# A feed-forward whose inner layer is turned by transposing transfers, its down projection in quarters among the gate and up blocks

## The chip, the cores and the metric

One core of one Trainium2 chip runs the kernel as one program. The metric is the device time of one execution in microseconds; of the kernel before, three executions were timed. Lower is better.

## The reference

One transformer block in float32 on 8 sequences of 512 rows with 512 features. A cross attention over a context of 120 rows (16 heads of 32) comes first, then a feed-forward with quantised activations and ternary weights; both add to their input. The feed-forward is the part that the change touches:

```python
def _weight_quant(w):
    scale = 1.0 / jnp.clip(jnp.mean(jnp.abs(w)), 1e-05)
    return jnp.clip(jnp.round(w * scale), -1.0, 1.0) / scale

def _act_quant(x):
    scale = 127.0 / jnp.clip(jnp.max(jnp.abs(x), axis=-1, keepdims=True), 1e-05)
    return jnp.clip(jnp.round(x * scale), -128.0, 127.0) / scale

def _bitlinear(x, w):
    return jnp.einsum('bsi,oi->bso', _act_quant(x), _weight_quant(w))

gate = jax.nn.silu(_bitlinear(x, w_gate))     # 512 -> 2048
up = _bitlinear(x, w_up)                      # 512 -> 2048
return _bitlinear(gate * up, w_down)          # 2048 -> 512
```

The inner layer gate * up has 2048 columns per row. Its scale is the largest absolute value of the whole row, so nothing of a row can be quantised before all of its 2048 values are there.

## The kernel before, in words

The 4096 rows are 32 tiles of 128 rows (NS = 32). The attention runs first, in 32 slots; its results go to memory tile by tile (x1 with the tile's scale, and xq, the quantised and turned input of the feed-forward in bfloat16), while the weights are made ternary. The ternary weights (w_tern) then stay in SBUF.

The feed-forward goes over the tiles in steps. Each engine has its own list of instructions, written out by hand in its block of the program, and the engines meet only at semaphores; `over_tiles` calls each engine's `step(t)` for the first and last tiles one by one and for those between in a hardware loop of four. Step t works on two tiles at once: TensorE makes the gate and up blocks of tile t + 1 and ends tile t.

For one tile, in order:

- `gate_up` (L739, L741): four blocks u of 512 inner columns. Each is four gate and four up matmuls, into banks GB[u % 2] and UB[u % 2]. A block may start when the silu and the product of the block two before it have emptied its banks (waits on gate_out and hid_out).
- `silu` on ScalarE (L932) makes gate from the gate bank; `hidden` on VectorE (L1190, L1193) multiplies it with the up bank into hid (float32) and takes the block's largest absolute value.
- `hidden_scale` on VectorE: five small operations give the row scale hq (L1207) and s_y.
- `round_hid` on ScalarE (L939): two halves of 1024 columns are scaled and rounded in place by adding a large constant, which leaves the integer in the low 16 bits of each float32.
- `turn_hid` on TensorE (L752): eight 128x128 transposes per half, reading those low 16 bits as float16, into bank HB[half]; between the gate and up blocks of the next tile.
- `turned_hid` on ScalarE (L946): each turned half goes from its bank to hid_t as bfloat16.
- `down` on TensorE (L763): sixteen matmuls, with 128 rows of hid_t as weights, into bank YB[t % 2], after the last gate and up block of the step.
- `finish` on VectorE (L1217) scales and adds x1; SP stores the result (`store_y`, L357) and loads the tile two ahead (`load_tile`, L349, L351).

In step 0 the last tiles of the attention are still finished (`rounded`, `turned_xq`, `normalised` on ScalarE at L862, L869, L856; `turn_xq` on TensorE at L658), in between the feed-forward's own work.

## Time and profile before

| | |
|---|---|
| median of 3 executions | 856.5 us (855.02 to 858.27) |
| the profiled execution | 855.99 us, its span 854.3 us |
| TensorE matmuls busy | 806.3 us, 94% of the span |
| VectorE, ScalarE, GpSimd busy | 582.3, 481.5, 201.7 us (68%, 56%, 24%) |
| mean granted TensorE clock | 0.988 |
| gate, up and down matmuls, busy | 195.0, 195.0 and 115.7 us |
| moved between memory and SBUF | 95.87 MB, 112 GB/s |

The attention takes the first 460 us or so and the feed-forward the rest. Busy time is the union of an engine's instructions; matmuls overlap each other, so that their mean duration (379 to 381 ns) is longer than the distance from one start to the next, and the starts in the timeline tell what one costs. In a timeline row the bracket at the end gives the engine's idle time before the instruction and what ended it.

### The profile page before, as it was taken

The page shows a single profiled execution, that of the slowest core. Times are in us where ns is not written, and L with a number is a line of the kernel's source. Part 1 is how long each engine was busy: PE and PEld are TensorE (multiplying, and loading weights), DVE is VectorE, ACT ScalarE, POOL GpSimd, SP SyncE. Part 2 cuts the span into 40 slices and gives each one's busy share as a digit, 9 for nine tenths or more (in the row PEclk, how much of TensorE's full clock was granted, in tenths as well). Part 3 has the DMA queues.
Part 4 walks back from the last instruction along what each step waited for, and adds up shares of the span by engine and source line. Part 5 has one row for each costly group of instructions (what it writes and reads, how often), then busy time and mean ns, then how long its engine had stood idle before and what let it go on. Part 6 is the DMA issues. An engine that isn't in the chain of part 4 may idle for free.

```text
span 854.3 us, 13964 instructions
## 1 busy us (share of the span) xinstructions
PE 806.3 (94%) x4642; PEld 448.2 (52%) x4642; DVE 582.3 (68%) x1206; ACT 481.5 (56%) x651; POOL 201.7 (24%) x320
## 2 busy tenths in 40 slices
PE   3788998999999999999997999999999999999997
PEld 3655655565555556655553444444454445444443
DVE  6378877787877778786666666666666666666663
ACT  2244354656656565565546386666666666666664
POOL 5433443444344444441223100000000000000000
PEclk9989999999999999999999999999999999999999
DMA  9353723344453534435457322111122111111110
GB/s 326 150 197 150 253 62 128 101 141 128 125 150 103 160 116 136 121 107 157 161 172 253 97 93 62 63 50 47 57 61 61 61 61 61 61 61 48 46 62 37
DMA packets 48372, 95.87 MB, mean 112 GB/s; under 512 B 5455, under 2 KB 14671, under 8 KB 48327
## 3 DMA queue, kind: packets, MB, share of 16 engines
q1 hardware_dynamic: 46560, 92.20, 33.2%
q10 hardware_dynamic: 1767, 3.10, 1.1%
q8 instruction: 25, 0.41, 0.2%
q14 instruction: 20, 0.16, 0.1%
HBM read 68.00 MB, written 27.28 MB: 112 GB/s over the span
## 4 chain that ended last, share of the span: by engine, by line
PE 80%; DVE 10%; DMA 5%; issue 2%; ACT 1%; POOL 1%; SPq 1%; ACTq 0%
PE bank L739 13%; PE bank L741 13%; PE bank L763 13%; PE bank L668 12%; PE bank L602 10%; DVE part L1050 7%; PE bank L643 3%; PE bank L752 3%; DMA w_abs<-in_w_all 3%; PE bank L616 3%; PE bank L650 3%; PE bank L633 3%; DMA x_in<-in_x 2%; DVE w_sums L1115 1%; PE bank L620 1%
## 5 line engine op out<-in xcount | busy, mean ns | idle before, releaser
L739 PE MATMUL bank<-w_tern,xq_b 128*128 128x512 bf16 x512 | 195.0, 381 | 0.5 <-DVE hid L1190 0.5
L741 PE MATMUL bank<-w_tern,xq_b 128*128 128x512 bf16 x512 | 195.0, 381 | 0.0
L1190 DVE TENSOR_TENSOR hid<-bank,gate 128x512 f32<-128x512 f32 x128 | 88.5, 692 | 110.9 <-ACT gate L932 108.6
L932 ACT ACTIVATE gate<-bank,s_gu 128x512 f32<-128x512 f32 x128 | 87.6, 685 | 61.8 <-PE bank L741 57.6
L763 PE MATMUL bank<-w_tern,hid_t 128*128 128x512 bf16 x512 | 115.7, 379 | 2.0 <-ACT hid_t L946 1.4
L668 PE MATMUL bank<-wo_sb,att_t 128*128 128x512 f32 x256 | 116.6, 599 | 0.0
L939 ACT ACTIVATE hid<-hid,consts,hq 128x1024 f32<-128x1024 f32 x64 | 75.9, 1234 | 71.1 <-DVE hq L1207 71.1
L1193 DVE TENSOR_REDUCE hmax<-hid 128x1 f32<-128x512 f32 x128 | 87.8, 686 | 4.4
L1050 DVE TRANSPOSE_TENSOR_REDUCE part<-bank 128x16 f32<-128x512 f32 x128 | 80.3, 684 | 13.3 <-PE bank L620 13.3
L556 POOL TENSOR_TENSOR s_gu<-x_b,w_mean 128x2 f32<-128x2 f32 x32 | 6.3, 197 | 325.2 <-DMA x_b<-x_d 325.2
L763 PEld LDWEIGHTS bank<-w_tern,hid_t 128*128 128x128 bf16 x512 | 49.9, 98 | 62.3 <-issue 5.8
L739 PEld LDWEIGHTS bank<-w_tern,xq_b 128*128 128x128 bf16 x512 | 50.3, 98 | 55.9 <-issue 3.2
L741 PEld LDWEIGHTS bank<-w_tern,xq_b 128*128 128x128 bf16 x512 | 50.3, 98 | 53.6 <-issue 1.7
L668 PEld LDWEIGHTS bank<-wo_sb,att_t 128*128 128x128 f32 x256 | 46.4, 190 | 47.4 <-issue 46.8
L946 ACT ACTIVATE hid_t<-bank,consts 128x1024 bf16<-128x1024 f16 x64 | 70.7, 1107 | 0.0
L849 ACT ACTIVATE probs<-bank 128x512 f32<-128x512 f32 x128 | 65.7, 605 | 3.2 <-PE bank L633 3.2
L474 POOL TENSOR_TENSOR spread<-mm,near 128x512 fp32r<-128x512 f32 x32 | 33.6, 1051 | 131.8 <-DVE mm L1062 80.9
L856 ACT ACTIVATE z<-x,nmr,rstd 128x512 f32<-128x512 f32 x32 | 26.1, 816 | 58.6 <-POOL nmr L486 58.6
L458 POOL TENSOR_SCALAR x_in<-x_in,mv,rstd 128x512 f32<-128x512 f32 x28 | 58.3, 2082 | 2.9
L827 ACT ACTIVATE xn_hi<-bank 128x512 fp32r<-128x512 f32 x32 | 19.1, 597 | 70.0 <-PE bank L582 70.0
L1090 DVE TENSOR_TENSOR x<-bank,x_res 128x512 f32<-128x512 f32 x32 | 22.1, 692 | 40.7 <-PE bank L668 40.7
L834 ACT ACTIVATE k_hi<-bank,bk_sb 128x120 fp32r<-128x120 f32 x32 | 11.6, 361 | 57.7 <-PE bank L592 57.7
(106 smaller groups left out, 1279.6 us busy)
## 6 DMA issues: line engine op xcount, KB each, us to landing
w_abs<-in_w_all SPq DMA_DIRECT2D x24, 512.0 KB, 5.9
w_raw<-in_w_all SPq DMA_DIRECT2D x24, 512.0 KB, 5.0
x_d<-x SPq DMA_DIRECT2D x32, 256.5 KB, 3.0
x_b<-x_d SPq DMA_DIRECT2D x32, 256.5 KB, 2.7
x_in<-in_x SPq DMA_DIRECT2D x32, 256.0 KB, 4.2
x_res<-in_x SPq DMA_DIRECT2D x32, 256.0 KB, 3.9
out_y<-y_out SPq DMA_DIRECT2D x32, 256.0 KB, 2.0
w_d<-w_t SPq DMA_DIRECT2D x24, 256.0 KB, 5.2
```

Source lines behind the costliest of these rows:

```text
L602: mm_ = nc.tensor.matmul(where[:], w_part[:, c, m * P:(m + 1) * P], x_part[b % 2][:, c, :], start=(k == 0 and c == 0), stop=(k == 2 and c ...
L668: mm_ = nc.tensor.matmul(where[:], att_t[:, b % 2, m, j * P:(j + 1) * P], wo_sb[:, m, :], start=(m == 0), stop=(m == G - 1))
L739: nc.tensor.matmul(gates[:], xq_b[:, four, c, :], w_tern[:, unit_place(u), c, :], start=(c == 0), stop=(c == KC - 1))
L741: mm_ = nc.tensor.matmul(ups[:], xq_b[:, four, c, :], w_tern[:, unit_place(FU + u), c, :], start=(c == 0), stop=(c == KC - 1))
L763: mm_ = nc.tensor.matmul(YB[two][:], hid_t[:, two, f, :], w_tern[:, unit_place(2 * FU + f // KC), f % KC, :], start=(f == 0), stop=(f == F ...
L849: nc.scalar.activation(probs[:, hl, :], SC[hl][:], ACT.Exp).then_inc(probs_out, 1)
L932: nc.scalar.activation(gate[:, u % 2, :], (where or GB[u % 2])[:], ACT.Silu, scale=s_gu[:, four, 0:1])\
L939: nc.scalar.activation(hid[:, two, cols], hid[:, two, cols], ACT.Identity, scale=hq[:, two:two + 1], bias=consts[:, 3:4]).then_inc(hid_rou ...
L946: nc.scalar.activation(hid_t[:, two, 8 * half:8 * half + 8, :].rearrange("p f n -> p (f n)"), HB[half][:].bitcast(F16), ACT.Identity, bias ...
L1050: nc.vector.tensor_reduce(part[:, hl * 16:(hl + 1) * 16], SC[hl][:].rearrange("p (j r) -> p j r", r=32), AX_X, ALU.max, apply_transpose=Tr ...
L1190: nc.vector.tensor_tensor(hid[:, two, cols], (where or UB[u % 2])[:], gate[:, u % 2, :], ALU.mult)\
L1193: nc.vector.tensor_reduce(hmax4[:, two, u:u + 1], hid[:, two, cols], AX_X, ALU.max, apply_absolute_value=True).then_inc(hid_max, 1)
```

## The change

The rounded inner layer is cast to bfloat16 in SBUF on ScalarE (`cast_hid`, into the new tile hid_q), and SP sends each half of 128x1024 through a transposing transfer into hid_t, which has four buffers instead of two (`turn_hid` is now SP's). TensorE's transposes, their two banks and the evictions on ScalarE are gone. The constant of the rounding is now the plain one, and the cast subtracts it again.

The down projection of a tile starts one step later: step t makes the gate and up blocks of tile t + 1 and the down projection of tile t - 1, a quarter (four matmuls) behind each block. `finish`, `store_y` follow one step later as well. On ScalarE a step begins with the silu of the next tile, and each half is rounded and cast behind a silu. Four tiles instead of two are written out at either end, and on SP the stores of the attention's last tiles stand around the first two transfers. gate and y_out move to the room of x_in, and hid_t takes more of the room it had.

```diff
 def over_tiles(eng, step):
 
-    for t in (0, 1):
+    for t in range(4):
         step(Lin(t))
-    with eng.Fori(0, (NS - 4) // 4) as i:
+    with eng.Fori(0, (NS - 8) // 4) as i:
         for k in range(4):
-            step(Lin(2 + k, 4, i))
-    for t in (NS - 2, NS - 1):
+            step(Lin(4 + k, 4, i))
+    for t in range(NS - 4, NS):
         step(Lin(t))
...
-        hid_t, at = place("hid_t", [P, 2, F // P, P], BF16, region_t)
-        gate, at = place("gate", [P, 2, 512], F32, at)
+        hid_t, at = place("hid_t", [P, 4, F // P, P], BF16, region_t)
+        assert at <= cursor[0]
+
+        wo_sb = sb("wo_sb", [P, KC, D])
+        region_x = cursor[0]
+        x_in = sb("x_in", [P, 4, D])
+        gate, at = place("gate", [P, 2, 512], F32, region_x)
         y_out, at = place("y_out", [P, 2, D], F32, at)
         assert at <= cursor[0]
-
-        wo_sb = sb("wo_sb", [P, KC, D])
-        x_in = sb("x_in", [P, 4, D])
+        hid_q = sb("hid_q", [P, 2, F], BF16)
...
-            for t in range(28, NS):
+            for t in (28, 29):
                 store_x1(t)
                 store_xq(t)
+            store_x1(30)
+
+            def turn_hid(t, half, four, two):
+                if t > 3:
+                    done = held(sp, t - 3)
+                    sp.wait_ge(y_done, 1)
+                    sp.wait_ge(y_done, done)
+                done = held(sp, t * 2 + half + 1)
+                sp.wait_ge(hid_cast, 1)
+                sp.wait_ge(hid_cast, done)
+                sp.dma_start_transpose(hid_t[:, four, 8 * half:8 * half + 8, :],
+                                       hid_q[:, two, half * (F // 2):(half + 1) * (F // 2)])\
+                    .then_inc(hid_t_in[four][half], 16)
 
             def step(t):
-                if not t.a and t.c == 1:
+                if not t.a and t.c == 2:
                     for k in range(4):
                         sp.wait_ge(x1_stored[k], 16 * NS // 4)
                     for k in range(2):
                         sp.wait_ge(xq_stored[k], 16 * NS // 2)
-                if t.a or t.c > 0:
-                    store_y(t - 1, (t.c + 1) % 2)
-                if t.a:
+                if t.a or t.c > 1:
+                    store_y(t - 2, t.c % 2)
+                if t.a or 2 <= t.c < NS - 2:
 
                     load_tile(t + 2, (t.c + 2) % 4)
+                for half in range(2):
+                    turn_hid(t, half, t.c % 4, t.c % 2)
+                if not t.a and t.c == 0:
+                    store_x1(31)
+                    store_xq(30)
+                    store_xq(31)
 
             over_tiles(sp, step)
+            store_y(Lin(NS - 2), NS % 2)
             store_y(Lin(NS - 1), (NS - 1) % 2)
...
-            def turn_hid(t, half, two):
-                pe.wait_ge(hid_rounded, count(t * 2 + half + 1))
-                if t * 2 + half - 1 > 0:
-                    pe.wait_ge(hid_t_out, count(t * 2 + half - 1))
-                halves = hid[:, two, :].bitcast(F16)
-                for k in range(8):
-                    f = 8 * half + k
-                    mm_ = nc.tensor.transpose(HB[half][:, k * 64:(k + 1) * 64].bitcast(F16),
-                                              halves[:, 2 * f * P:2 * (f + 1) * P:2], ident16[:])
-                mm_.then_inc(hid_turned, 1)
-
-            def down(t, two):
-                pe.wait_ge(hid_t_out, count(t * 2 + 2))
-                if t - 1 > 0:
+            def down(t, quarter, four, two):
+                if quarter % 2 == 0:
+                    pe.wait_ge(hid_t_in[four][quarter // 2], count(((t - four) // 4) * 16 + 16))
+                if quarter == 0 and t - 1 > 0:
                     pe.wait_ge(y_out_s, count(t - 1))
-                for f in range(F // P):
-                    if not t.a and t.c == 0 and f % KC == 0:
-                        pe.wait_ge(w_tern_in[2 * FU + f // KC], 16)
-                    mm_ = nc.tensor.matmul(YB[two][:], hid_t[:, two, f, :],
-                                           w_tern[:, unit_place(2 * FU + f // KC), f % KC, :],
-                                           start=(f == 0), stop=(f == F // P - 1))
-                mm_.then_inc(y_done, 1)
+                if not t.a and t.c == 0:
+                    pe.wait_ge(w_tern_in[2 * FU + quarter], 16)
+                for c in range(KC):
+                    mm_ = nc.tensor.matmul(YB[two][:], hid_t[:, four, quarter * KC + c, :],
+                                           w_tern[:, unit_place(2 * FU + quarter), c, :],
+                                           start=(quarter == 0 and c == 0), stop=(quarter == 3 and c == KC - 1))
+                if quarter == 3:
+                    mm_.then_inc(y_done, 1)
...
             def step(t):
                 peeled = None if t.a else t.c
-                more = peeled != NS - 1
                 nxt = (t.c + 1) % 4
+                if peeled == 1:
+                    pe.wait_ge(att_out, NS)
+                if peeled == 2:
+                    pe.wait_ge(xq_out, NS)
                 for u in range(FU):
-                    if more:
+                    if peeled != NS - 1:
                         gate_up(t + 1, u, nxt)
-                    if u in (1, 2):
-                        if peeled == 0:
-                            pe.wait_ge(x1_out, 30 + u)
-                        turn_hid(t, u - 1, t.c % 2)
-                    if peeled == 0 and u != 2:
+                    if peeled != 0:
+                        down(t - 1, u, (t.c + 3) % 4, (t.c + 1) % 2)
+                    elif u != 2:
                         pe.wait_ge(xq_out, 28 + (u + 1) // 2)
                         turn_xq(28 + (u + 1) // 2)
                 if peeled == 0:
-                    pe.wait_ge(att_out, NS)
-                if peeled == 1:
-                    pe.wait_ge(xq_out, NS)
-                down(t, t.c % 2)
-                if peeled == 0:
                     pe.wait_ge(xq_out, 31)
                     turn_xq(31)
 
             over_tiles(pe, step)
+            for u in range(FU):
+                down(Lin(NS - 1), u, (NS - 1) % 4, (NS - 1) % 2)
...
-            def round_hid(t, two):
-                act.wait_ge(h_step, count(t * 5 + 4))
-                for half in range(2):
-                    cols = slice(half * (F // 2), (half + 1) * (F // 2))
-                    nc.scalar.activation(hid[:, two, cols], hid[:, two, cols], ACT.Identity,
-                                         scale=hq[:, two:two + 1], bias=consts[:, 3:4]).then_inc(hid_rounded, 1)
-
-            def turned_hid(t, half, two):
-                act.wait_ge(hid_turned, count(t * 2 + half + 1))
-                if t - 1 > 0:
-                    act.wait_ge(y_done, count(t - 1))
-                nc.scalar.activation(hid_t[:, two, 8 * half:8 * half + 8, :].rearrange("p f n -> p (f n)"),
-                                     HB[half][:].bitcast(F16), ACT.Identity, bias=consts[:, 1:2]).then_inc(hid_t_out, 1)
+            def round_hid(t, half, two):
+                if half == 0:
+                    act.wait_ge(h_step, count(t * 5 + 4))
+                cols = slice(half * (F // 2), (half + 1) * (F // 2))
+                nc.scalar.activation(hid[:, two, cols], hid[:, two, cols], ACT.Identity,
+                                     scale=hq[:, two:two + 1], bias=consts[:, 5:6]).then_inc(hid_rounded, 1)
+
+            def cast_hid(t, half, four, two):
+                act.wait_ge(hid_rounded, count(t * 2 + half + 1))
+                if t > 1:
+                    act.wait_ge(hid_t_in[(four + 2) % 4][half], count(((t - 2 - (four + 2) % 4) // 4) * 16 + 16))
+                cols = slice(half * (F // 2), (half + 1) * (F // 2))
+                nc.scalar.activation(hid_q[:, two, cols], hid[:, two, cols], ACT.Identity,
+                                     bias=consts[:, 2:3]).then_inc(hid_cast, 1)
...
-                round_hid(t, two)
+                if more:
+                    silu(t + 1, 0, nxt)
                 if first:
                     rounded(29)
-                if more:
-                    silu(t + 1, 0, nxt)
+                round_hid(t, 0, two)
+                cast_hid(t, 0, t.c % 4, two)
                 if first:
                     turned_xq(28)
                     normalised(30)
                 if more:
                     silu(t + 1, 1, nxt)
-                turned_hid(t, 0, two)
+                round_hid(t, 1, two)
+                cast_hid(t, 1, t.c % 4, two)
                 if first:
                     turned_xq(29)
                     normalised(31)
                     rounded(30)
                 if more:
                     silu(t + 1, 2, nxt)
-                turned_hid(t, 1, two)
...
-                        dve.wait_ge(hid_turned, count((t - 1) * 2))
+                        dve.wait_ge(hid_cast, count((t - 1) * 2))
...
-                finish(t, t.c % 4, t.c % 2)
+                if t.a or t.c > 0:
+                    finish(t - 1, (t.c + 3) % 4, (t.c + 1) % 2)
 
             over_tiles(dve, step)
+            finish(Lin(NS - 1), (NS - 1) % 4, (NS - 1) % 2)
```

TensorE, before: in step 1 of the feed-forward (the later steps are alike), from one set of transposes (bank<-ident,hid) past one gate and up block to the down projection (bank<-w_tern,hid_t).

```order
L752 MATMUL bank<-ident_93,hid 128x128 [waits hid_t_out,hid_rounded]
L752 MATMUL bank<-ident_93,hid 128x128 x7
L739 MATMUL bank<-w_tern,xq_b 128x512 [waits hid_out,gate_out]
L741 MATMUL bank<-w_tern,xq_b 128x512
...
L763 MATMUL bank<-w_tern,hid_t 128x512 [waits hid_t_out,xq_out]
L763 MATMUL bank<-w_tern,hid_t 128x512 x15
```

The same place in the new order (here in step 2), over three blocks:

```order
L777 MATMUL bank<-w_tern,hid_t 128x512 [waits hid_t_in10]
L777 MATMUL bank<-w_tern,hid_t 128x512 x3
L763 MATMUL bank<-w_tern,xq_b 128x512 [waits hid_out,gate_out]
L765 MATMUL bank<-w_tern,xq_b 128x512
...
L777 MATMUL bank<-w_tern,hid_t 128x512 x4
L763 MATMUL bank<-w_tern,xq_b 128x512 [waits hid_out,gate_out]
L765 MATMUL bank<-w_tern,xq_b 128x512
...
L777 MATMUL bank<-w_tern,hid_t 128x512 [waits hid_t_in11]
L777 MATMUL bank<-w_tern,hid_t 128x512 x3
```

The transposes are gone; four down matmuls stand behind each block, those of quarters 0 and 2 with a wait for a landed half (hid_t_in).

ScalarE, before: step 0, from the first tile's rounding (hid<-hid) on; gate is a silu, z and xq belong to the attention's last tiles.

```order
L939 ACTIVATE hid<-hid,consts,hq 128x1024 [waits h_step]
L939 ACTIVATE hid<-hid,consts,hq 128x1024
L862 ACTIVATE z<-z,consts,rq 128x512 [waits z_step]
L932 ACTIVATE gate<-bank,s_gu 128x512 [waits hid_out,s_gu_out,gu_done]
L869 ACTIVATE xq<-bank,consts 128x512 [waits xq_stored0,xq_turned]
L856 ACTIVATE z<-x_74,nmr_111,rstd_110 128x512 [waits xq_turned,rstd2_step]
L932 ACTIVATE gate<-bank,s_gu 128x512 [waits hid_out,gu_done]
L946 ACTIVATE hid_t<-bank,consts 128x1024 [waits hid_turned]
L869 ACTIVATE xq<-bank,consts 128x512 [waits xq_stored1,xq_turned]
```

And in the new order, from the first silu of that step on:

```order
L945 ACTIVATE gate<-bank,s_gu 128x512 [waits hid_out,s_gu_out,gu_done]
L875 ACTIVATE z<-z,consts,rq 128x512 [waits z_step]
L952 ACTIVATE hid<-hid,consts,hq 128x1024 [waits h_step]
L960 ACTIVATE hid_q<-hid,consts 128x1024 [waits hid_rounded]
L882 ACTIVATE xq<-bank,consts 128x512 [waits xq_stored0,xq_turned]
L869 ACTIVATE z<-x_75,nmr_112,rstd_111 128x512 [waits xq_turned,rstd2_step]
L945 ACTIVATE gate<-bank,s_gu 128x512 [waits hid_out,gu_done]
L952 ACTIVATE hid<-hid,consts,hq 128x1024
L960 ACTIVATE hid_q<-hid,consts 128x1024 [waits hid_rounded]
```

The silu has moved ahead of the rounding, which is split in two, each half with its cast (hid_q) behind it.

SP, in the new order: from the attention's last stores into steps 0 to 2.

```order
L346 DMA x_d<-x_75 128x513 [waits z_step]
L439 DMA_TRANSPOSE hid_t<-hid_q 128x8x128 [waits hid_cast] x2
L346 DMA x_d<-x_75 128x513 [waits z_step]
L350 DMA xq_d<-xq 128x512 [waits xq_out] x2
L439 DMA_TRANSPOSE hid_t<-hid_q 128x8x128 [waits hid_cast] x2
L361 DMA out_y<-y_out 128x512 [waits xq_stored0,xq_stored1,x1_stored3,y_out_s,x1_stored2,x1_stored1,x1_stored0]
L353 DMA xq_b<-xq_d 128x512
L355 DMA x_b<-x_d 128x513
L439 DMA_TRANSPOSE hid_t<-hid_q 128x8x128 [waits hid_cast] x2
L361 DMA out_y<-y_out 128x512 [waits y_out_s]
L353 DMA xq_b<-xq_d 128x512
L355 DMA x_b<-x_d 128x513
```

The transposing transfers stand one pair per step behind the stores and loads, and each waits for its cast.

## Rows read from the trace of the kernel before

**Rows 1.** Page, heading: span and instructions.

```profile
span 854.3 us, 13964 instructions
```

**Rows 2.** Busy us per engine (and instructions) from 540.00 to 765.20 us; granted clock, transfers.

```profile
540.00:765.20 225.20, 225.20 (x1282) 111.79 (x1281) 142.57 (x281) 141.05 (x161) 3.94 (x20) 1.00 0.18 58
```

**Rows 3.** Timeline of one tile, TensorE: start, us, engine, line, operation.

```profile
606.78 0.38 PE L739 MATMUL bank<-w_tern,xq_b 128*128 128x512 bf16 x1
...
610.02 0.38 PE L741 MATMUL bank<-w_tern,xq_b 128*128 128x512 bf16 x1
...
610.24 0.61 PE L752 MATMUL bank<-ident,hid 128*128 128x128 f16 x8
...
610.68 0.38 PE L739 MATMUL bank<-w_tern,xq_b 128*128 128x512 bf16 x1
...
614.59 3.62 PE L763 MATMUL bank<-w_tern,hid_t 128*128 128x512 bf16 x16
...
618.04 0.38 PE L739 MATMUL bank<-w_tern,xq_b 128*128 128x512 bf16 x1
```

**Rows 4.** Timeline, start of the feed-forward, ScalarE and TensorE.

```profile
490.33 2.36 ACT L939 ACTIVATE hid<-hid,consts,hq 128x1024 f32<-128x1024 f32 x2
...
492.59 0.80 ACT L862 ACTIVATE z<-z,consts,rq 128x512 f32<-128x512 f32 x1
...
493.75 0.69 ACT L932 ACTIVATE gate<-bank,s_gu 128x512 f32<-128x512 f32 x1 [0.36 <-PE bank L741]
...
502.11 0.71 ACT L869 ACTIVATE xq<-bank,consts 128x512 bf16<-128x512 f16 x1
...
504.73 0.38 PE L739 MATMUL bank<-w_tern,xq_b 128*128 128x512 bf16 x1
```

**Rows 5.** Timeline, end of the span: last up matmul, last sum.

```profile
839.43 0.38 PE L741 MATMUL bank<-w_tern,xq_b 128*128 128x512 bf16 x1
...
851.00 0.75 DVE L1217 SCALAR_TENSOR_TENSOR y_out<-bank,s_y,x_b 128x512 f32<-128x512 f32 x1 [6.94 <-PE bank L763]
```

**Rows 6.** Groups of ScalarE by shape: busy us, mean ns of one | idle before.

```profile
L939 ACT ACTIVATE hid<-hid,consts,hq 128x1024 f32<-128x1024 f32 x64 | 75.9, 1234 | 71.1 <-DVE hq L1207 71.1
...
L946 ACT ACTIVATE hid_t<-bank,consts 128x1024 bf16<-128x1024 f16 x64 | 70.7, 1107 | 0.0
...
L883 ACT ACTIVATE w_t<-w_raw,consts 128x1024 bf16<-128x1024 f32 x24 | 27.6, 1149 | 0.8
```

**Rows 7.** Timeline of the same tile, hand-offs after its last up matmul.

```profile
614.78 0.69 ACT L932 ACTIVATE gate<-bank,s_gu 128x512 f32<-128x512 f32 x1 [0.48 <-PE bank L741]
...
615.50 0.69 DVE L1190 TENSOR_TENSOR hid<-bank,gate 128x512 f32<-128x512 f32 x1 [0.76 <-ACT gate L932]
...
617.84 1.24 ACT L939 ACTIVATE hid<-hid,consts,hq 128x1024 f32<-128x1024 f32 x1 [2.37 <-DVE hq L1207]
```

**Rows 8.** Timeline, issues on SP in one tile.

```profile
608.12 0.36 SPq L357 DMA_DIRECT2D out_y<-y_out  x1
...
609.20 0.33 SPq L351 DMA_DIRECT2D x_b<-x_d  x1
```

**Rows 9.** Transfers from 520 to 820 us: queue (packets, MB, share); issues (KB, us to landing).

```profile
q1 hardware_dynamic: 11399, 17.33, 18.3%
...
out_y<-y_out SPq DMA_DIRECT2D x26, 256.0 KB, 2.0
```

**Rows 10.** Issues of the whole span: KB each, median us to landing.

```profile
x_in<-in_x SPq DMA_DIRECT2D x32, 256.0 KB, 4.2
...
ctx_sb<-in_ctx_t SPq DMA_DIRECT2D x8, 240.0 KB, 4.7
```

**Rows 11.** Timeline, TensorE after a pause in the hand-over to the feed-forward.

```profile
468.89 1.93 PE L650 MATMUL bank<-probs,ones 120*32 120x512 f32 x8 [4.40 <-ACT xq L869]
...
470.76 0.61 PE L739 MATMUL bank<-w_tern,xq_b 128*128 128x512 bf16 x1
...
474.08 0.38 PE L739 MATMUL bank<-w_tern,xq_b 128*128 128x512 bf16 x1
```

More of the change, by code:

```diff
@@ L235, in build @@
         hq = sb("hq", [P, 2])
-        s_y = sb("s_y", [P, 2])
+        s_y = sb("s_y", [P, 4])
         bank = [stack.enter_context(nc.psum_tensor(f"bank{i}", [P, 512], F32)) for i in range(8)]
         SC, PJ, OX, PV, DEN = bank[0:4], bank[4], bank[5], bank[6], bank[7]
-        GB, UB, HB, YB = bank[0:2], bank[2:4], bank[4:6], bank[6:8]
+        GB, UB, YB = bank[0:2], bank[2:4], bank[6:8]
         x1_d = nc.dram_tensor("x1_d", [NS, P, X1W], F32)
@@ L264, in build @@
         x1_b_in = [sem(f"x1_b_in{k}") for k in range(4)]
+        hid_t_in = [[sem(f"hid_t_in{k}{half}") for half in range(2)] for k in range(4)]
         y_stored = [sem(f"y_stored{k}") for k in range(2)]
@@ L269, in build @@
         pv_done, o_proj, xq_turned, w_sum = sem("pv_done"), sem("o_proj"), sem("xq_turned"), sem("w_sum")
-        gu_done, hid_turned, y_done = sem("gu_done"), sem("hid_turned"), sem("y_done")
+        gu_done, y_done = sem("gu_done"), sem("y_done")
         wq_hi_out, xn_hi_out, q_hi_out, k_hi_out = sem("wq_hi_out"), sem("xn_hi_out"), sem("q_hi_out"), sem("k_hi_out")
@@ L274, in build @@
         w_round, w_t_out, w_abs_act = sem("w_round"), sem("w_t_out"), sem("w_abs_act")
-        gate_out, hid_rounded, hid_t_out = sem("gate_out"), sem("hid_rounded"), sem("hid_t_out")
+        gate_out, hid_rounded, hid_cast = sem("gate_out"), sem("hid_rounded"), sem("hid_cast")
         ln1_step, xn_first = sem("ln1_step"), sem("xn_first")
@@ L1208, in hidden_scale @@
                     .then_inc(h_step, 1)
-                nc.vector.tensor_scalar(s_y[:, c], hcl[:, c], w_mean[:, 2:3], 1.0 / 127.0, ALU.mult, ALU.mult)\
+                nc.vector.tensor_scalar(s_y[:, four:four + 1], hcl[:, c], w_mean[:, 2:3], 1.0 / 127.0, ALU.mult, ALU.mult)\
                     .then_inc(h_step, 1)
@@ L1216, in finish @@
                     dve.wait_ge(y_stored[two], count(((t - two) // 2) * 16))
-                nc.vector.scalar_tensor_tensor(out=y_out[:, two, :], in0=YB[two][:], scalar=s_y[:, two:two + 1],
+                nc.vector.scalar_tensor_tensor(out=y_out[:, two, :], in0=YB[two][:], scalar=s_y[:, four:four + 1],
                                                in1=x1_b[:, four, 0:D], op0=ALU.mult, op1=ALU.add)\
```

## The prediction

> **What bounds the kernel now.** I read the span first [rows 1]: 854.3 us inside an execution of 855.99 us, so 1.7 us lie around the span; this execution is 0.5 us under the median of the three runs, 856.5 us. Then the busy time of the feed-forward in its steady part [rows 2]: in 225.2 us TensorE is busy for 225.20 us at a granted clock of 1.00, while ScalarE has 141.05 us and VectorE 142.57 us, 63% each. The timeline of one tile [rows 3] says what TensorE's time consists of. A tile goes from the gate matmul at 606.78 us to the one at 618.04 us: 11.26 us, and 225.2 us are 20 of them. The sixteen down matmuls take from 614.59 to 618.04 us, 0.2156 us each. There are 48 matmuls of that size per tile, 10.35 us (10.344 us in what follows). The rest is the turning: from the last up matmul before it (610.02) to the next gate matmul (610.68) pass 0.66 us where one slot would be 0.2155 us, so eight transposes cost 0.445 us and two sets 0.89 us. 10.34 + 0.89 = 11.23 us: there is practically no gap. TensorE is the bound here, and the transposes are the only thing on it that isn't arithmetic.
>
> **What the change takes away.** Steps 1 to 30 of the feed-forward lose both sets of transposes: 11.26 to 10.344 us, if nothing else becomes late. Before, from the start of step 1 (504.73 us [rows 4]) to the start of the very last up matmul (839.43 us [rows 5]) pass 334.70 us. After, the same stretch is 29 steps of 10.344 us, then in step 30 three blocks with their quarters (3 x 2.586 us) and seven slots of the fourth: 309.24 us. **Gain 25.5 us.** What hides under TensorE, and what that cover has to hold:
>
> ScalarE: the two evictions of turned halves (1.107 us) become two casts. Their form isn't in the feed-forward of before, but the weights' sign pass has the same 128x1024 float32 to bfloat16 in SBUF: 1.149 us [rows 6]. Bounds: 1.107 (the eviction) and 1.234 us (the float32 rounding); I take 1.149. ScalarE then works 7.05 + 0.08 = 7.13 of 10.34 us. Order matters more. A silu starts 0.41 us after its last up matmul (614.37, one slot before 614.59, to 614.78), the rounding 3.47 us after the tile's last one (617.84) [rows 3, 7]. Count from the start of a step: its first silu is due at 1.92 us and ends at 2.6; the rounding of the tile before could start at 2.39, so it starts at 2.6; rounding, cast: 5.0; second silu (due 4.51) to 5.7; rounding, cast: 8.05; third silu (due 7.09) to 8.75; the product on VectorE (0.69 us) to 9.45. The gate block that waits for this starts at 10.34 us. So **0.9 us to spare**, and cost 0; without that cover each microsecond over it costs half a microsecond per tile, since the chain spans two tiles.
>
> SP and the transfers: half 0 may be sent at 5.0 us and is wanted at 12.07 us (one step and one gate/up block later), half 1 at 8.05 for 17.24 us: 7.0 and 9.2 us to spare. On SP, three plain issues stand ahead, 0.54 us apart from 608.12 us on [rows 8]. They start when the sum of the tile two before is finished, at about 3.3 us of the step, and end by 5.0 us, so the turning waits for nothing there; the loads of the tile two ahead go out at 4 instead of 2 us, and with landings like that of the sum's store, 2.0 us [rows 9], they are there more than 3 us before use.
>
> The turning transfer itself stands nowhere in the trace. Lower bound: a plain 256 KB transfer in this stage lands in 2.0 us and holds SP for 0.36 us [rows 8, 9]. Upper bound: if a half is written in runs of 128 elements (256 bytes) it is 1024 packets; 11,399 packets took 18.3% of 16 engines in 300 us [rows 9], that is 77 ns each, so a half would fill the 16 engines for 4.9 us. Between: the context loads, 480-byte runs, land in 4.7 us where x tiles of 256 KB in 2 KB runs take 4.2 us [rows 10], so 384 packets more cost 0.5 us, 1.3 ns each; 896 more than a plain transfer give 2.0 + 1.2 = 3.2 us. I take 3.2 us, since that row is a difference of run length alone: hidden under the 7.0 us.
>
> The Trainium skill (page "DMA: Bandwidth & Descriptors", section "Latency and other measured facts") gives transposing transfers an effective 261 GB/s; as an estimate that makes 1.0 us of data time per half, inside the two bounds, and would leave the sum as it is.
>
> **What it adds at the ends.** Start: in step 0 ScalarE is the bound. Before, the tile's two roundings (2.36 us from 490.33) and a rounding of z (0.80 us) ran while ScalarE still waited for the first gate/up block, and from its silu at 493.75 to the end of the xq eviction (502.11 + 0.71) it was busy for 9.07 us nearly without a gap [rows 4]. The new order puts these roundings behind that silu: 9.07 + 2.36 + 0.80 + 2 x 0.04 = 12.3 us, so the eviction ends at 506.1 and, with the last turn of xq between, step 1 starts at 506.4 instead of 504.73 us. The down projection of tile 0 that filled TensorE there before now stands in step 1, so nothing covers it: **loss 1.7 us** (0 if the roundings overlap better, 4 if the waits add up). In that stretch TensorE stands idle for several microseconds. After such a pause of 4.40 us the next gate/up block ran 470.76 to 474.08 us, 3.32 instead of 1.72 us, at the lower of the clock's two levels [rows 11]: **loss 1.6 us** (0 to 3.2).
>
> End: before, the last up matmul starts at 839.43, the last sum at 851.00, and 3.3 us later the span ends [rows 5]: 14.87 us. After, from that matmul: rounding at 3.47, cast ready at 5.9, transfer landed at 9.1; second half cast at 8.25, landed at 11.45. TensorE finished the tile before at about 4.5 us and paused, so the first eight down matmuls run at 0.427 us to 12.5, the other eight at 0.2155 us to 14.25; the sum starts 0.2 us later, and 3.3 us make 17.75 us. **Loss 2.9 us** (1.2 with 2.0 us of landing and full clock, 5 with 4.9 us).
>
> Sum: 25.5 - 1.7 - 1.6 - 2.9 = 19.3 us; 855.99 - 19.3 = 836.7 us for the profiled execution, 837 us for the median of runs.
>
> **Rivals.** (A) *The transfer engines become the bound; slower.* Place: the wait for the turned half ahead of down quarters 0 and 2. Per tile two halves plus the other traffic, 18.3% of 11.26 = 2.06 us. It decides from 4.14 us per half on (2 x 4.14 + 2.06 = 10.34) and loses to before from 4.6 us. At the upper bound of 4.9 us a tile takes 11.9 us: 30 x 1.5 = 46 us above my forecast, 883 us. SP gives nearly the same point: 1.6 us of plain issues and two holds fill 10.34 us at 4.4 us per hold. For it: nothing in the trace shows such packets, and 77 ns is what packets cost here. Against: those 77 ns belong to packets of 1.5 KB on average, and the context loads put the price of more packets far lower.
>
> (B) *The blocks of 128 columns pass one after the other.* Then a half takes eight landings; with the 2.0 us of [rows 9] 16 us, a tile 33.6 us, and the kernel about 1535 us. Against it: the transposes on TensorE show how a pipelined row of blocks behaves, 0.056 us each. The Trainium skill speaks against this change here: page "VectorE: DVE Perf Modes", section "The three transpose paths", gives 390 ns for a 128x128 block on TensorE and 1309 ns by the transfers' crossbar. Taken as a rate, as an estimate, that would be 10.5 us a half, some 22.6 us a tile and about 1205 us; the trace doesn't agree with the first figure as a rate, 0.445 us for eight blocks [rows 3], so I read the second as a latency too.
>
> (C) *The slack on ScalarE is eaten*, by casts over 1.149 us, later hand-offs or landings that slow down the loads. If the chain is 1.8 us longer than I counted, 0.9 us per two tiles remain: 30 x 0.45 = 13 us, 850 us. For it: the chain has twelve hand-offs and I allowed each under 0.05 us. Against: it would need 0.15 us more in every one.
>
> That TensorE's time is saved to no end because it waits anyway is ruled out by [rows 2]: busy for all of 225.2 us.
>
> **How the numbers follow.** Forecast 0.80 (829 with the ends free and a fast landing, to 846 with both dear), C 0.07, A 0.09, B 0.04. About 0.5%, 4.3 us, is what a measurement of this kernel can tell from no change. Over 0.5% faster: the forecast and the milder part of C, 0.83; within: the harsher part of C and the edge of A, 0.05; slower: A beyond 4.6 us and B, 0.12. The range 829 to 850 us holds nearly all of the forecast and most of C, 0.80 or a little more.
>
> **What would show it.** Right: a steady tile of 10.34 us, TensorE without gaps from step 2 to step 30, casts near 1.15 us, the turning issues landing within 7 us, ScalarE's first step ending near 506 us, a last stretch near 18 us with matmuls at half pace. Wrong: idle time of TensorE ahead of down quarters whose releaser is a transfer (A, B), or ahead of gate blocks released by the product on VectorE (C).

## The result, and the profile after

Four executions of the changed kernel took 831.81 to 836.96 us, median 836.13 us; the kernel before, run beside them, had a median of 857.38 us. The ratio is 0.9729, with an interval of 0.9701 to 0.9756: faster by 21 us, where 837 us and a range of 829 to 850 us had been forecast. The profiled execution took 836.48 us, its span 834.7 us, 19.6 us less than [rows 1].

The page of the changed kernel, its heading, the busy times of the engines, and from the groups (busy us, mean ns of one, idle before) the two instructions that took the place of [rows 6], and the down matmuls:

```profile
span 834.7 us, 12917 instructions
...
PE 780.3 (93%) x4097; PEld 422.0 (51%) x4130; DVE 577.9 (69%) x1206; ACT 482.9 (58%) x651; POOL 200.9 (24%) x320
...
L777 PE MATMUL bank<-w_tern,hid_t 128*128 128x512 bf16 x499 | 130.1, 383 | 5.1 <-DMA hid_t<-hid_q 4.4
...
L960 ACT ACTIVATE hid_q<-hid,consts 128x1024 bf16<-128x1024 f32 x64 | 73.5, 1148 | 3.0
L952 ACT ACTIVATE hid<-hid,consts,hq 128x1024 f32<-128x1024 f32 x64 | 78.7, 1230 | 2.4 <-DVE hq L1222 2.4
```

The cast takes 1148 ns, the rounding 1230 ns as before. In the whole span TensorE waited 4.4 us for turned halves: that is one wait, at the end, as will be seen. A steady stretch, window of 240 us (columns as in [rows 2]):

```profile
540.00:780.00 240.00, 238.79 (x1091) 108.82 (x1112) 162.06 (x329) 164.11 (x186) 4.48 (x23) 1.00 0.47 113
```

There are more weight loads than matmuls in this row, 1112 against 1091, so some records of matmuls are missing; the list of waits has none of TensorE in this stretch. ScalarE's 164.11 us are 68%, and the transfers' share has gone from 0.18 to 0.47. One steady tile, from its timeline, answers to [rows 3, 7, 8]:

```profile
641.95 0.38 PE L763 MATMUL bank<-w_tern,xq_b 128*128 128x512 bf16 x1
...
643.68 1.03 PE L777 MATMUL bank<-w_tern,hid_t 128*128 128x512 bf16 x4
...
644.60 1.23 ACT L952 ACTIVATE hid<-hid,consts,hq 128x1024 f32<-128x1024 f32 x1
...
647.16 4.12 SPq L439 DMA_TRANSPOSE hid_t<-hid_q  x2
...
648.82 1.15 ACT L960 ACTIVATE hid_q<-hid,consts 128x1024 bf16<-128x1024 f32 x1
...
650.58 0.69 DVE L1205 TENSOR_TENSOR hid<-bank,gate 128x512 f32<-128x512 f32 x1 [1.48 <-ACT gate L945]
...
652.31 0.38 PE L763 MATMUL bank<-w_tern,xq_b 128*128 128x512 bf16 x1
```

From the tile's first gate matmul at 641.95 to the next at 652.31 us pass 10.36 us (10.344 forecast), with the four down matmuls of a quarter straight behind the last up matmul and no transposes. The chain that has to fit into it is there too: rounding at 2.65 us of the step (2.6 forecast), the first half cast and sent at 5.2, the second half's cast begun at 6.9. The last silu but one begins on ScalarE at 649.88, its product ends at 651.27, and the gate block that waits for it begins at 652.31: 1.04 us, of which the hand-over takes its part, where 0.9 us to spare had been counted.

The transfers from 520 to 800 us (columns as in [rows 9]) and, from the view of the tile hid_t, the issues and landings of its transfers (ns, and us):

```profile
q1 hardware_dynamic: 68688, 31.88, 47.4%
...
out_y<-y_out SPq DMA_DIRECT2D x27, 256.0 KB, 2.0
...
hid_t<-hid_q SPq DMA_TRANSPOSE x54, 3.2
```

```profile
L439 SPq DMA_TRANSPOSE hid_t<-hid_q x64: 1232/1237/1447, 504.1 to 825.3; - x64
...
DMA to landing us min/median/max: 3.0/3.1/3.9
```

An issue holds SP for 1.24 us, and a half lands 3.1 us later, for which 3.2 us had been taken. The packets answer the question on which rival A rested. Per tile there are 68,688 / (280 / 10.36) = 2542, before 11,399 / (300 / 11.26) = 428, so a half is 1057 packets: the guess of 1024 was right. But the 47.4% of 10.36 us are 4.91 us per tile and the 18.3% before 2.06 us, so a half takes 1.43 us of the sixteen engines, 22 ns per packet and not 77.

The start of the feed-forward, TensorE and ScalarE (answers to [rows 4, 11]):

```profile
494.71 0.69 ACT L945 ACTIVATE gate<-bank,s_gu 128x512 f32<-128x512 f32 x1 [3.33 <-PE bank L765]
...
499.04 0.61 PE L682 MATMUL bank<-ident,z 128*128 128x128 f16 x4 [2.42 <-ACT xq L882]
...
499.87 0.63 PE L765 MATMUL bank<-w_tern,xq_b 128*128 128x512 bf16 x1 [0.22 <-issue]
...
502.41 0.38 PE L765 MATMUL bank<-w_tern,xq_b 128*128 128x512 bf16 x1
...
506.30 0.68 ACT L882 ACTIVATE xq<-bank,consts 128x512 bf16<-128x512 f16 x1
507.04 0.40 PE L682 MATMUL bank<-ident,z 128*128 128x128 f16 x4 [1.95 <-ACT xq L882]
507.27 0.38 PE L763 MATMUL bank<-w_tern,xq_b 128*128 128x512 bf16 x1
```

Step 1 begins at 507.27 instead of 504.73 us, 2.54 us later. Of these, 0.96 us were there before step 0 could do anything: the same gate/up block started at 492.78 against 491.82 us, and the two profiled executions are already 0.85 us apart at 441 us, inside the attention. Step 0 itself is 1.58 us longer (1.7 forecast). ScalarE is the bound in it, after waiting 3.33 us ahead of its first silu. The matmuls after the pause did run at the lower level of the clock, 0.43 us apart from 499.87 to 502.41 us (granted clock 0.51), but inside step 0, where TensorE waits for ScalarE anyway; step 1 runs at full pace (1.00).

The end, from the last up matmul on (answers to [rows 5]):

```profile
816.99 0.38 PE L765 MATMUL bank<-w_tern,xq_b 128*128 128x512 bf16 x1
...
820.46 1.24 ACT L952 ACTIVATE hid<-hid,consts,hq 128x1024 f32<-128x1024 f32 x1 [2.37 <-DVE hq L1222]
...
822.98 3.54 SPq L439 DMA_TRANSPOSE hid_t<-hid_q  x2
...
826.07 5.31 PE L777 MATMUL bank<-w_tern,hid_t 128*128 128x512 bf16 x16 [4.39 <-DMA hid_t<-hid_q]
...
831.42 0.75 DVE L1232 SCALAR_TENSOR_TENSOR y_out<-bank,s_y,x_b 128x512 f32<-128x512 f32 x1 [8.95 <-PE bank L777]
```

Rounding 3.47 us after the last up matmul, the first half sent at 5.99 and landed at 9.08, sixteen matmuls mostly at the slower pace (granted clock 0.61 from 826.07 to 830.50 us) in 5.31 us, the sum, 3.3 us more: 17.71 us (17.75 forecast), where it was 14.87 us before. Between the two ends lie 507.27 to 816.99 us: 309.72 us (309.24 forecast) instead of 334.70. So 24.98 - 2.54 - 2.84 = 19.6 us.

### The profile page after: what moved, and what is told of

Its sections match the earlier page's. It is cut to its first block, busy times and chain, and to the rows that moved or that the text cites. A ratio compares the mean times of both kernels' runs of the same rounds, so it can differ in the third digit from the quotient of the medians.

```text
span 834.7 us, 12917 instructions
## 1 busy us (share of the span) xinstructions
PE 780.3 (93%) x4097; PEld 422.0 (51%) x4130; DVE 577.9 (69%) x1206; ACT 482.9 (58%) x651; POOL 200.9 (24%) x320
## 4 chain that ended last, share of the span: by engine, by line
PE 78%; DVE 11%; DMA 5%; ACT 3%; issue 2%; POOL 1%; SPq 0%; ACTq 0%
PE bank L765 13%; PE bank L777 13%; PE bank L692 13%; PE bank L763 12%; PE bank L626 10%; DVE part L1065 8%; PE bank L667 3%; PE bank L640 3%; DMA w_abs<-in_w_all 3%; PE bank L674 3%; PE bank L657 3%; DMA x_in<-in_x 2%; DVE w_sums L1130 1%; PE bank L652 1%; PE bank L644 1%
## 5 line engine op out<-in xcount | busy, mean ns | idle before, releaser
L765 PE MATMUL bank<-w_tern,xq_b 128*128 128x512 bf16 x512 | 195.8, 382 | 1.2 <-issue 0.2
L763 PE MATMUL bank<-w_tern,xq_b 128*128 128x512 bf16 x492 | 188.2, 383 | 0.0
L777 PE MATMUL bank<-w_tern,hid_t 128*128 128x512 bf16 x499 | 130.1, 383 | 5.1 <-DMA hid_t<-hid_q 4.4
L952 ACT ACTIVATE hid<-hid,consts,hq 128x1024 f32<-128x1024 f32 x64 | 78.7, 1230 | 2.4 <-DVE hq L1222 2.4
L960 ACT ACTIVATE hid_q<-hid,consts 128x1024 bf16<-128x1024 f32 x64 | 73.5, 1148 | 3.0
L692 PEld LDWEIGHTS bank<-wo_sb,att_t 128*128 128x128 f32 x256 | 46.4, 190 | 47.4 <-issue 46.8
L1042 DVE SCALAR_TENSOR_TENSOR q_lo<-bank,bq_sb,q_hi 128x512 fp32r<-128x512 f32 x32 | 24.0, 751 | 28.1 <-ACT q_hi L854 28.1
```

Of the source, the lines that this page charges most:

```text
L692: mm_ = nc.tensor.matmul(where[:], att_t[:, b % 2, m, j * P:(j + 1) * P], wo_sb[:, m, :], start=(m == 0), stop=(m == G - 1))
L763: nc.tensor.matmul(gates[:], xq_b[:, four, c, :], w_tern[:, unit_place(u), c, :], start=(c == 0), stop=(c == KC - 1))
L765: mm_ = nc.tensor.matmul(ups[:], xq_b[:, four, c, :], w_tern[:, unit_place(FU + u), c, :], start=(c == 0), stop=(c == KC - 1))
L777: mm_ = nc.tensor.matmul(YB[two][:], hid_t[:, four, quarter * KC + c, :], w_tern[:, unit_place(2 * FU + quarter), c, :], start=(quarter == ...
L952: nc.scalar.activation(hid[:, two, cols], hid[:, two, cols], ACT.Identity, scale=hq[:, two:two + 1], bias=consts[:, 5:6]).then_inc(hid_rou ...
L960: nc.scalar.activation(hid_q[:, two, cols], hid[:, two, cols], ACT.Identity, bias=consts[:, 2:3]).then_inc(hid_cast, 1)
```

## The experiments

Theory: in the steady part the gain is TensorE's time for transposes and nothing else, the new road through ScalarE and the transfers being covered; what is given back at both ends is the length of that road, uncovered. Rivals: some of the gain comes from the new order or the four buffers; the transfers are near their limit; ScalarE's slack is wide.

**The transposes put back on TensorE.** Two sets of eight, of a constant into the two banks that the change left free, with nothing waiting for them:

```diff
+                    if peeled != 0 and u in (1, 2):
+                        for k in range(8):
+                            nc.tensor.transpose(bank[3 + u][:, k * 64:(k + 1) * 64].bitcast(F16), ident16[:], ident16[:])
```

> The changed kernel with eight 128x128 transposes on TensorE (of a constant, result unused) put back behind the gate/up blocks 1 and 2 of each step; order, transfers and ScalarE as changed. Theory (the gain is TensorE time of the transposes): a tile goes from 10.36 to about 11.25 us, 30 steps give +26.7 us, about 863 us. Rival (the gain comes from the quarters and the later down projection, which fill waits): the transposes fit into waits and the time stays below 845 us.

Measured: 864.63 us, ratio to the kernel before 1.0066 (1.0045 to 1.0087), span 862.6 us; the tile from sum to sum 11.256 us, against 11.259 us before the change. Its steady stretch:

```profile
540.00:780.00 240.00, 240.00 (x1363) 119.05 (x1362) 148.18 (x297) 149.65 (x170) 4.08 (x21) 1.00 0.44 105
```

TensorE is busy throughout, 0.89 us per tile have come back and with them the whole gain of the steady part. Both ends still cost more than before: from the first turn of xq in step 0 to step 1 pass 12.76 us as in the changed kernel (11.18 before), and the end takes 16.6 us against 14.87 us before, so the whole is 0.7% slower than the kernel before. With the transposes in place, the order and the buffers are worth nothing in the steady part, where TensorE had no gaps that they could fill; what four buffers are worth beside two was not tried.

**The down projection whole, behind the four blocks.** This undoes the second part of the change:

```diff
-                    if peeled != 0:
-                        down(t - 1, u, (t.c + 3) % 4, (t.c + 1) % 2)
...
+                for u in range(FU):
+                    if peeled != 0:
+                        down(t - 1, u, (t.c + 3) % 4, (t.c + 1) % 2)
```

> The changed kernel with the four quarters of the down projection behind the four gate/up blocks of the step instead of one behind each. Theory (the quarters give ScalarE time for the roundings and casts between two silus): the second silu still ends at about 5.7 us of the step, but the fourth block wants its bank at 5.2 us, so TensorE waits about 1.3 us per tile, 30 x 1.3 = +39 us, about 875 us. Rival (only the removed transposes count, the place of the down matmuls is free): 836 us.

Measured: 874.29 us, ratio 1.0183 (1.0144 to 1.0221), tile 11.732 us. From the list of waits of 540 to 780 us (us in total, times, longest us):

```profile
PE bank L763 <- DVE hid L1206: 18.9, 20, 1.0
```

And in the timeline of one tile the first gate matmul of the fourth block:

```profile
643.41 0.38 PE L763 MATMUL bank<-w_tern,xq_b 128*128 128x512 bf16 x1 [0.98 <-DVE hid L1206]
```

Once per tile the fourth gate block waits for the product of the block two before it: the matmul ahead of it starts at 642.05 us, 1.36 us earlier, where one slot is 0.22 us, so 1.14 us are lost; the third block starts about a quarter of a microsecond late in the same way. Together that is the 1.37 us by which the tile is longer than the changed kernel's. With four blocks in a row, 1.72 us apart, the chain of silu, rounding, cast, silu on ScalarE cannot keep up, and the 3.45 us of down matmuls that would give it time come in one piece behind. In that form the transfers in place of transposes would have made the kernel slower by 1.8%; with this order of ScalarE's work, the gain needs the quarters between the blocks.

**Each half sent two and three times.** The copies go to spare room, with a wait of ScalarE before hid_q is written again:

```diff
+                if t.a or t.c >= 2:
+                    for k in range(2):
+                        sp.dma_start_transpose(dups[k][:, two, half],
+                                               hid_q[:, two, half * (F // 2):(half + 1) * (F // 2)])\
+                            .then_inc(dup_in[two][half], 16)
```

> The changed kernel that sends each half of tiles 2 to 31 once more, into room nobody reads. Theory (transfers are hidden with room to spare; a half costs the engines about 1.45 us and SP 1.24 us): per tile the engines work 4 x 1.45 + 2.06 = 7.9 us and SP 6.6 us of 10.36, so the middle stays and only the end may grow by up to 1 us: 836 to 838 us. Rival (transfers share what TensorE or ScalarE need, so that they cost in proportion): a visibly longer tile, 0.3 us each or +9 us.

> The same, each half sent three times in all. Theory by the engines' busy share: 6 x 1.45 + 2.06 = 10.8 us per tile, over 10.36, so the transfers become the bound: about +12 us, 848 us, with TensorE waiting for landed halves or for the loads. Rival by SP's hold alone: 6 x 1.24 + 1.6 = 9.0 us, still hidden, 836 to 839 us.

Measured: 836.31 us twice, 838.51 us three times; ratios 0.9731 (0.9705 to 0.9756) and 0.9767 (0.9751 to 0.9783), of which the second overlaps the changed kernel's own interval; the tile 10.362 and 10.363 us. Three times, the steady stretch and its transfers from 520 to 800 us:

```profile
540.00:780.00 240.00, 240.00 (x1114) 108.78 (x1113) 162.02 (x328) 164.24 (x186) 4.48 (x23) 1.00 1.01 215
```

```profile
q1 hardware_dynamic: 180261, 59.59, 101.5%
...
x_b<-x_d SPq DMA_DIRECT2D x27, 256.5 KB, 3.0
out_y<-y_out SPq DMA_DIRECT2D x27, 256.0 KB, 2.2
...
dup<-hid_q SPq DMA_TRANSPOSE x107, 3.4
hid_t<-hid_q SPq DMA_TRANSPOSE x54, 3.4
```

Six halves per tile are sent instead of two and land 0.2 us later; the share of the sixteen engines is 1.01, and TensorE still waits for none of them in this stretch. So I was wrong to read that share as a resource that runs out at 1: by it, six halves and the other traffic filled a tile (10.5 us of 10.36), and the kernel should have slowed down.

But not everything is on time any more. On SP the copies stand between the halves that are used, here in one steady tile:

```profile
649.44 2.71 SPq L447 DMA_TRANSPOSE dup<-hid_q  x2
...
652.38 1.24 SPq L442 DMA_TRANSPOSE hid_t<-hid_q  x1
```

The second half is issued 2.5 us after its cast ended (649.91 us), and from one store to the next (646.53 to 656.64 us) the issues follow one another in 10.1 us, where 9.0 us had been expected: SP's list is all but full. The 7.0 and 9.2 us that the prediction counted as spare for the two halves cover this in the middle, but not at the end, as the view of the tile hid_t shows for the whole execution (who waited, us and times; landings in us):

```profile
  PE bank L788: 5.3, 3
...
DMA to landing us min/median/max: 3.1/3.3/5.3
```

TensorE waits three times, the first time 1.80 us at 821.63 us for a half of tile 30, where the changed kernel waits once, and the stretch from the last up matmul on takes 18.95 instead of 17.71 us. So six halves per tile lie close to the edge, on SP at least; whether SP or the engines give way first was not tried.

**More work on ScalarE.** Behind each cast an operation of the same size, 128x1024 floats, whose result nobody reads:

```diff
+                if t.a or t.c >= 2:
+                    nc.scalar.activation(x_res[:, 2 * half:2 * half + 2, :], x_in_copy[:, 2 * half:2 * half + 2, :], ACT.Identity)
```

> The changed kernel with one more 128x1024 operation on ScalarE (about 1.2 us, result unused) behind each cast from tile 2 on. ScalarE's work grows from 7.1 to 9.5 us of a 10.36 us tile. Theory (a chain over two tiles with 0.9 us to spare): 2 x 1.2 - 0.9 = 1.5 us over two tiles, 0.75 us per tile, 29 x 0.75 = +22 us, about 858 us, TensorE waiting for the product on VectorE. Rival (ScalarE costs only once its busy time is over TensorE's): no change, 836 us.

Measured: 870.52 us, ratio 1.0167 (1.0134 to 1.0200), tile 11.505 us: 1.14 us more per tile where about 0.75 had been expected, and 12 us more in all. One tile of it in the timeline, ScalarE and VectorE, and the block that waits:

```profile
642.02 1.24 ACT L946 ACTIVATE gate<-bank,s_gu 128x512 f32<-128x512 f32 x2
...
643.56 0.38 PE L764 MATMUL bank<-w_tern,xq_b 128*128 128x512 bf16 x1 [1.02 <-DVE hid L1208]
...
644.05 0.68 DVE L1208 TENSOR_TENSOR hid<-bank,gate 128x512 f32<-128x512 f32 x1
...
646.13 0.21 DVE L1225 TENSOR_SCALAR hq<-hrc,s_gu 128x1 f32<-128x1 f32 x1
...
646.38 1.24 ACT L953 ACTIVATE hid<-hid,consts,hq 128x1024 f32<-128x1024 f32 x1
...
652.54 1.04 ACT L964 ACTIVATE x_res<-wo_sb 128x1024 f32<-128x1024 f32 x1
653.49 1.24 ACT L946 ACTIVATE gate<-bank,s_gu 128x512 f32<-128x512 f32 x2
```

The loop is closed within one tile, and it runs over ScalarE and VectorE: the silus of the tile's last two blocks at 642.02, their two products (the second at 644.05) and maxima, the row scale (646.13), the rounding (646.38), cast, extra operation, the next tile's second silu, the second half's rounding, cast, extra operation, and the next pair of silus at 653.49: 11.47 us. The profile's chain of what ended last goes this way from tile to tile, and TensorE is not in it; the gate block at 643.56, the first of the next tile, waits for the first of the two products. (Its silu ends at 646.31 us, only just ahead of the rounding, so the way over TensorE is nearly as long.)

The extra operations take a place of 0.95 us each (from one's start to the next's), so without them the loop is 9.6 us long, 0.8 us under the tile of 10.36. The changed kernel itself gives nearly the same slack: here the gate block starts 0.15 us after the product that it waits for, and there the distance was 1.04 us, which leaves 0.89 us. So the slack that the prediction counted, 0.9 us, was about right. What was wrong is its price: beyond the slack, the whole excess is paid in each tile (1.89 - 0.8 = 1.1 us, measured 1.14), not half of it. Only this one size of extra work was tried.

**The ends.** At the start, step 0 rounds and casts the first half of tile 0, and rounds the second and a tile of z, before its first silu, in the 3.33 us in which ScalarE waited; at the end, the last tile alone is turned on TensorE with an eviction on ScalarE, as before the change. Each alone, and both. The core of the two edits, first the start:

```diff
+                if first:
+                    round_hid(t, 0, two)
+                    cast_hid(t, 0, t.c % 4, two)
+                    round_hid(t, 1, two)
+                    rounded(29)
                 if more:
                     silu(t + 1, 0, nxt)
...
+                for k in range(8):
+                    f = 8 * half + k
+                    mm_ = nc.tensor.transpose(bank[4 + half][:, k * 64:(k + 1) * 64].bitcast(F16),
+                                              halves[:, 2 * f * P:2 * (f + 1) * P:2], ident16[:])
```

> The changed kernel whose step 0 rounds tile 0 (both halves, and casts the first) before its first silu, as the kernel before did. Theory (step 0 is bound by ScalarE, which idles 3.3 us there): step 1 starts about 3 us earlier, 833 us. Rival (step 1 can't start earlier, because the first turned half lands only at 507 us or the pause of TensorE then costs half pace): 836 us.

> The changed kernel that turns the last tile (31) on TensorE with two evictions on ScalarE, as the kernel before did for every tile; no transfer for that tile. Theory: the stretch from the last up matmul to the end goes from 17.7 to 14.9 us, 833.3 us. Rival (the end is set by ScalarE's chain and the store alone): 836 us.

> Both, the start of step 0 and the end on TensorE. Theory: the two gains add, about 5.8 us under the changed kernel, 830 us. Rival: one of them is nil or takes back the other, 833 us or more.

Measured: the start alone 833.8 us (829.09 to 836.05, ratio 0.9718, 0.9690 to 0.9745), the end alone 832.91 us (0.9726, 0.9702 to 0.9750), both 830.45 us (829.08 to 833.58, 0.9694, 0.9670 to 0.9718). The profiled execution with both has a span of 827.5 us. Its start and its end:

```profile
494.75 0.39 PE L684 MATMUL bank<-ident,z 128*128 128x128 f16 x4
...
503.70 0.40 PE L684 MATMUL bank<-ident,z 128*128 128x128 f16 x4 [1.95 <-ACT xq L894]
503.94 0.38 PE L765 MATMUL bank<-w_tern,xq_b 128*128 128x512 bf16 x1
...
813.66 0.38 PE L767 MATMUL bank<-w_tern,xq_b 128*128 128x512 bf16 x1
...
820.56 3.63 PE L781 MATMUL bank<-w_tern,hid_t 128*128 128x512 bf16 x15 [0.38 <-ACT hid_t L1005]
```

From the turn of xq in step 0 (494.75 us here, 494.51 in the changed kernel) to the start of step 1 it takes 9.19 instead of 12.76 us, and from the last up matmul to the end 13.84 instead of 17.71 us, with the sixteen matmuls (fifteen of them in the records) at full pace again: by the stages 7.4 us. In the profiled run with the start alone the same stretch takes 9.18 us, but that execution reached it 3.2 us later, out of the attention, so its span of 834.3 us doesn't show the gain.

Because single executions scatter by several microseconds, the changed kernel and the version with both ends mended ran once more, side by side, in six executions each.

> The changed kernel once more, beside the version with both ends mended, because their medians were not taken side by side: 834 to 838 us, tile 10.36 us, as in the first comparison.

> If the two ends are worth what their stages showed (3.6 us at the start, 3.9 us at the end), 7 us under the changed kernel of the same comparison, 827 to 831 us. If the stages only move the time elsewhere (rival), within 2 us of it, 834 to 837 us.

Measured: 834.45 us (831.66 to 837.89) and 829.78 us (826.88 to 832.37); ratios 0.9727 (0.9697 to 0.9757) and 0.9667 (0.9638 to 0.9695). The version with both ends beats both kernels. The stages are again 3.58 us (12.76 against 9.18) and 3.8 us (17.7 against 13.9) apart; the medians 4.7 us. I put the rest down to the scatter. One window of the attention, first of the profiled execution of the changed kernel that the sections above read, then of its second one, whose span was 829.9 us (columns as in [rows 2]):

```profile
40.00:80.00 40.00, 35.88 (x208) 23.36 (x207) 29.59 (x55) 16.30 (x31) 11.63 (x12) 0.89 0.48 171
```

```profile
40.00:80.00 40.00, 35.86 (x217) 23.71 (x215) 31.00 (x58) 18.26 (x35) 11.63 (x12) 0.96 0.50 185
```

The same program got a clock of 0.89 in this window in one execution and of 0.96 in the other, and reached step 0's turn of xq at 494.51 and at 489.69 us: 4.8 us, which is the difference of the two spans. That the clock makes this difference is not shown. The run with the start alone, whose attention is the same, got 0.91, more than the first of them, and came later still, at 497.67 us:

```profile
40.00:80.00 40.00, 35.55 (x210) 23.43 (x209) 29.93 (x56) 16.31 (x31) 11.62 (x12) 0.91 0.48 171
```

So this scatter arises in the attention, from a cause that stays open. It is the stages that tell such small edits apart.

## Why the prediction was right, and where it was not

The steady tile: 10.362 us against 10.344. The middle stretch 309.72 against 309.24 us, a gain of 24.98 against 25.5. That it is TensorE's time for the transposes is shown by putting them back. The casts cost 1.148 us (1.149 taken from the weights' sign pass), the landings 3.1 us (3.2), the end lost 2.84 us (2.9). These steps held, by number and by mechanism.

Three steps did not. *The loss of 1.6 us at half pace in step 1* did not occur. The pause and the slower matmuls after it came, but earlier, inside step 0, where ScalarE is the bound and covers them. The pause right before step 1, 1.95 us, was followed by full pace; the one that the estimate was taken from, 4.40 us [rows 11], was twice as long. The length of a pause doesn't decide it, though: with the transposes put back, the last tile's down matmuls ran at full pace (granted clock 1.00) behind a pause of 3.48 us:

```profile
855.07 1.90 PE L777 MATMUL bank<-w_tern,hid_t 128*128 128x512 bf16 x8 [3.48 <-DMA hid_t<-hid_q]
```

What does decide it stays open. The sum came out right by chance: 0.96 us, with which the profiled execution already arrived from the attention, and 0.5 us of gain less than forecast stood in the place of these 1.6 us. Since two executions of the changed kernel arrived there 4.8 us apart, the 1 us between forecast and median is closer than such scatter lets one expect; it is the single stages that bear the prediction out. *The price of rival C*, half a microsecond per tile for each over the slack, was wrong: the loop over ScalarE and VectorE closes within one tile, and the full excess is paid. It would have made that case 837 + 30 x 0.9 = 864 us rather than 850 us, so the range's upper end was drawn too close for it. *The upper bound of rival A*, 77 ns per packet, was too high by a factor of 3.5 (22 ns), since it was taken from packets of 1.5 KB; A's chance of 0.09 rested on it. And its point of decision, the transfers' busy share reaching 1, does not decide: at 1.01 TensorE waited for nothing in the steady part, and it was SP's list that was nearly full.

Rival B did not come: a half of eight blocks lands in 3.1 us. The Trainium skill's 1309 ns for a 128x128 block (page "VectorE: DVE Perf Modes", section "The three transpose paths") is not a rate here: eight such would, as an estimate, be 10.5 us. The 261 GB/s that the Trainium skill's page "DMA: Bandwidth & Descriptors", section "Latency and other measured facts", gives for a non-contiguous middle dimension are nearer: 256 KB in 1.43 us of the sixteen engines are 183 GB/s. The prediction placed the 1.0 us that follow from them inside its two bounds; they lie below both, 2.0 and 4.9 us, and so does the measured 1.43 us, since a time of the engines was set beside a landing.

The forecast held because each stage had its own terms, the two ends apart from the steady part. One thing it did not ask: what the first part of the change is worth without the second. I had counted the quarters between the blocks as given due times of ScalarE's chain; without them the kernel would have lost 1.8%.

## What to carry to other kernels

In this kernel, work that moved from the bound engine to a longer road was free in the steady part because that road's chain fits into one turn of the loop, and how the bound engine's remaining work is spread over the turn decided whether it fits. Look for such a loop on the other engines, and where it closes within one turn count the excess in full. At both ends of the loop the longer road stands open, so keep the short one there: the old way for the last tile, and the first tile's work moved into a wait, gave another 5 us of median. Bound what a transfer can cost by sending it two and three times over, and not by its share of busy time; watch the issuing engine's list as well.

## What was not expected of the hardware

A transposing transfer of 128x1024 bfloat16 within SBUF is about 1057 packets, takes 1.43 us of the sixteen engines' time, holds its issuer for 1.24 us (0.33 to 0.36 us for a plain one) and lands in 3.1 us. With a busy share of 1.01 by the profile, 215 GB/s, plain transfers landed in 3.0 and 2.2 us instead of 2.9 and 2.0 us, so a share of 1 did not mean here that transfers pile up. Pauses of TensorE of 2.42 and 4.40 us were followed by matmuls at the lower level of its clock for 2.5 and 3.3 us at least, pauses of 1.95 and 3.48 us were not.
